# Two-layer adjacency network on one core: five of eight half tiles of the attention scores taken from 96 stacked rows

**Trace summary.** How to read it: one execution, slowest core, us unless ns; L and a number is a source line. 1 busy time by engine, 2 the same in 40 slices (tenths; PEclk the granted TensorE clock), 3 DMA queues, 4 the chain that set the end, 5 groups by cost and what they waited for, 6 DMA issues and landing times.

```text
span 904.3 us, 19975 instructions
## 1 busy us (share of the span) xinstructions
PE 813.0 (90%) x7059; PEld 655.9 (73%) x7059; DVE 676.2 (75%) x1575; ACT 602.7 (67%) x1236; POOL 377.0 (42%) x441
## 2 busy tenths in 40 slices
PE   4999969899999989983499999999999999997993
PEld 4999957677788867763277777778787777775662
DVE  6799849977777776667167777777777777774996
ACT  1677759867566455544277777777777877765674
POOL 5378600000002230007233665656666666644776
PEclk9999989999999999997699999999999999998997
DMA  8000000000000000010000000000000000000112
GB/s 311 1 2 1 1 1 1 0 1 1 1 0 1 1 1 0 1 51 2 0 2 2 3 2 1 0 0 0 0 0 0 0 0 0 1 3 1 47 58 82
DMA packets 5814, 13.10 MB, mean 14 GB/s; under 512 B 897, under 2 KB 2049, under 8 KB 5505
## 3 DMA queue, kind: packets, MB, share of 16 engines
q1 hardware_dynamic: 5760, 12.41, 3.7%
HBM read 8.21 MB, written 4.19 MB: 14 GB/s over the span
## 4 chain that ended last, share of the span: by engine, by line
PE 14%; POOL 12%; issue 10%; DVE 8%; ACT 7%; POOLq 0%; DVEq 0%; ACTq 0%
PE ps L1565 2%; PE ps L1483 2%; PE ps L1504 2%; ACT prob L1235 2%; POOL z L1102 2%; POOL rs L1093 2%; PE ps L1538 2%; POOL X L1129 2%; POOL x L1104 2%; POOL V L1116 2%; ACT probT L1244 2%; ACT z L1216 2%; POOL V L1118 1%; DVE bn L1447 1%; DVE y L1443 1%
## 5 line engine op out<-in xcount | busy, mean ns | idle before, releaser
L687 PE MATMUL ps<-Hhi,WX 128*128 128x512 f32 (+2 forms) x460 | 153.3, 398 | 10.2 <-ACT go_l L731 5.6
L1235 ACT ACTIVATE prob<-ps,negmax 128x256 f32<-128x256 f32 x256 | 100.6, 488 | 24.1 <-DVE negmax L1361 24.0
L687 PEld LDWEIGHTS ps<-Hhi,WX 128*128 128x128 f32 x460 | 87.8, 191 | 35.4 <-ACT go_l L731 12.1
L731 ACT ACTIVATE l_room<-ps,bias 128x512 f32<-128x512 f32 (+2 forms) x98 | 66.0, 673 | 64.7 <-PE ps L687 62.6
L1369 DVE TENSOR_TENSOR probT<-ps,probT 128x512 f16<-128x512 f32 x128 | 82.4, 685 | 35.5 <-ACT probT L1244 35.5
L796 POOL TENSOR_TENSOR Hsum<-Hhi,Hlo 128x512 f32<-128x512 f32 x12 | 18.6, 1572 | 201.3 <-DVE Hlo L784 201.3
L1361 DVE TENSOR_REDUCE negmax<-ps 128x4 f32<-128x1024 f32 x64 | 78.1, 1220 | 23.2 <-PE ps L1538 22.4
L687 PE MATMUL ps<-Hlo,WX 128*128 128x512 f32 (+2 forms) x230 | 90.9, 395 | 0.0
L687 PE MATMUL ps<-hhi_l,WH 128*128 128x512 f32 (+2 forms) x256 | 75.2, 396 | 7.2 <-DVE hhi_l L782 7.2
L1565 PEld LDWEIGHTS ps<-V,probT 128*128 128x128 f16 x2560 | 70.9, 96 | 14.0 <-issue 9.1
L1565 PE MATMUL ps<-V,probT 128*128 128x33 bf16 x2560 | 76.1, 178 | 5.3 <-DVE probT L1369 4.3
(11 more groups left out here) (198 smaller groups left out, 2167.5 us busy)
## 6 DMA issues: line engine op xcount, KB each, us to landing
X<-in_x SPq DMA_DIRECT2D x8, 512.0 KB, 7.9
out<-res SPq DMA_DIRECT2D x16, 256.0 KB, 2.0
W_raw<-in_Wih SPq DMA_DIRECT2D x1, 1024.0 KB, 12.0
W_raw<-in_Whh SPq DMA_DIRECT2D x1, 1024.0 KB, 13.2
l_room<-in_rows SPq DMA_DIRECT2D x1, 576.0 KB, 3.6
adjT<-in_adjT SPq DMA_DIRECT2D x1, 256.0 KB, 2.8
adj_sb<-in_adj SPq DMA_DIRECT2D x1, 256.0 KB, 4.3
l_room<-in_W SPq DMA_DIRECT2D x2, 128.0 KB, 3.3
```

The source lines that it names most:

```text
L687: return nc.tensor.matmul(ps[:, 4 * L + g, 0:N], W[:, w, p - 1, g * P:(g + 1) * P], v, start=start, stop=stop)
L731: a = nc.scalar.activation(buf[dst[g]][:, L, 0:N], ps[:, 4 * L + g, 0:N], ACT.Tanh if g == G else ACT.Sigmoid, bias=bias[:, 4 * (p - 1) + ...
L1235: last = nc.scalar.activation(prob[:, s % 2, h, :], scores(s)[:, h, :], ACT.Exp, bias=negmax[:, s % 2, h:h + 1])
```

**Starting point.**

| what | value |
|---|---|
| median of the executions | 906.0 us |
| the profiled execution, its own time | 906.09 us |
| its span in the trace | 904.3 us |
| busy in the span | PE 813.0 us (90%), DVE 676.2 (75%), ACT 602.7 (67%), POOL 377.0 (42%) |
| busy in the attention's 480 to 820 us | PE 331.24 of 340 us, DVE 263.59, ACT 264.84, POOL 198.75 |
| granted TensorE clock, same stretch | 1.00 |
| share of the DMA engines, same stretch | 0.00 |
| one unit of the attention (start of the same matmul in two units, 642.22 and 665.45 us) | 23.23 us |

**Reference program.**

```python
h = jnp.maximum(_layernorm(x, axis=-1), 0.0)
x = x + _L0_gnn_ref(h, adj, ...)                       # convolutions, LSTMs
h = jnp.maximum(_layernorm(x, axis=-1), 0.0)
x = x + _L1_gnn_ref(h, adj, adj, ...)
# in _L1_gnn_ref, H = 4, hd = 32:
q = (x1 @ Wq).reshape(B, N, H, hd).transpose(0, 2, 1, 3)
k = (x1 @ Wk).reshape(B, N, H, hd).transpose(0, 2, 1, 3)
v = (x1 @ Wv).reshape(B, N, H, hd).transpose(0, 2, 1, 3)
scores = jnp.einsum('bhnd,bhmd->bhnm', q, k) / np.sqrt(hd).astype(np.float32)
scores = jnp.where(adjacency[None, None] > 0, scores, jnp.float32(-1000000000.0))
attn = jax.nn.softmax(scores, axis=-1)
o = jnp.einsum('bhnm,bhmd->bhnd', attn, v)
```

**Change tried.** For each unit SyncE waits until both parts of q and k are there and copies them, head by head, from the 32 partitions of the head to three groups of 32 partitions of two new tiles: 24 DMAs of 32 partitions x 512 fp32 (64 KB) each. ScalarE may overwrite the high part of q only when all 24 of the unit before have landed. Five half tiles of a unit, (1,1), (2,0), (2,1), (3,0) and (3,1), then need one matmul of 96 contraction rows for each head instead of three of 32. TensorE waits for the 24 DMAs once per unit, behind the mask matmuls of (1,1). The new tiles share their memory with buffers of the MLP.

```diff
+STACKED = ((0, 0), (0, 1), (1, 0))
+STACK = len(STACKED)
...
+            stack_ctx = ctx.enter_context(ExitStack())
+            QS = sb("QS", [STACK * HD, HEADS, UW], F32R, stack_ctx)
+            KS = sb("KS", [STACK * HD, HEADS, UW], F32R, stack_ctx)
+            stack_ctx.close()
+            hid = sb("hid", [P, 2, 2, UW], F32, ctx)
+            y3 = sb("y3", [P, 2, UT, D], F32, ctx)
+            z3 = sb("z3", [P, 2, UT, D], F32, ctx)
...
+            stacked = count("stacked", 2 * STACK * HEADS * 16)
...
                 def _(sp):
                     for s in range(2):
                         stored[s].start(sp)
+                    stacked.start(sp)
+                    with sp.Fori(0, UNITS) as unit:
+                        sp.wait_ge(q_lo.sem, q_lo.done(unit))
+                        sp.wait_ge(k_lo.sem, k_lo.done(unit))
+                        sp.wait_ge(s_mm.sem, s_mm.done(unit - 1))
+                        for h in range(HEADS):
+                            rows_h = slice(h * HD, (h + 1) * HD)
+                            for n, (a, c) in enumerate(STACKED):
+                                rows_n = slice(n * HD, (n + 1) * HD)
+                                sp.dma_start(QS[rows_n, h, :].bitcast(F32), q[a][rows_h, :].bitcast(F32)).then_inc(stacked.sem, 16)
+                                sp.dma_start(KS[rows_n, h, :].bitcast(F32), k_[c][rows_h, :].bitcast(F32)).then_inc(stacked.sem, 16)
...
                     def qkv(unit, par):
                         act.wait_ge(q_mm.sem, q_mm.done(unit))
+                        act.wait_ge(stacked.sem, stacked.done(unit - 1))
...
-                        for n, (a, c) in enumerate(((0, 0), (0, 1), (1, 0))):
+                        if 2 * s + half >= 3:
+                            if (s, half) == (1, 1):
+                                pe.wait_ge(stacked.sem, stacked.done(unit))
+                            for bank in range(2):
+                                j = 2 * bank + half
+                                h = head(j)
+                                last = nc.tensor.matmul(scores(s)[:, j, :], QS[:, h, s * P:(s + 1) * P],
+                                                        KS[:, h, b * T:(b + 1) * T], start=False, stop=True)
+                            last.then_inc((s_half if half == 0 else s_mm).sem, 1)
+                            return
+                        for n, (a, c) in enumerate(STACKED):
```

More of the change, by code:

```diff
@@ L1015, in build @@
             v_ones = sem("v_ones")
+            stacked = count("stacked", 2 * STACK * HEADS * 16)
             PS_T, PS_O, PS_G = 4, 6, 7
-            hid = sb("hid", [P, 2, 2, UW], F32, ctx)
-            y3 = sb("y3", [P, 2, UT, D], F32, ctx)
-            z3 = sb("z3", [P, 2, UT, D], F32, ctx)
             res = sb("res", [P, 2, UT, D], F32, ctx)
```

**Forecast.** The prediction took TensorE to set the attention's pace, with SyncE's issuing of copies newly on its path. It summed (6.7 - 1.2 + 1.8) x 16 = 117 us, about 125 with longer landing, and forecast 1028 us, range 990 to 1060.

**Outcome.** The kernel now needs 19.4% more time.

The changed kernel takes 1081.36 us (1080.31 to 1082.55) against 905.54 us before (904.9 to 907.33) beside it: 1.194 times as long, 95% interval [1.192, 1.196]. That is 175.8 us more, 11 us for each of the 16 units, and outside the range that was forecast.

What follows compares the result with a forecast made beforehand.

Steps and rivals of the forecast that it cites:

- the main mechanism: Between k_lo and the fourth half tile's products: 24 DMAs issued in turn by SyncE, landing 6.7 us late in every unit.
- the price of one issue: SyncE's issues of the 24 copies: one every 0.47 us, so the last is issued 10.8 us after the first.
- a gain of 1.2 us: Five stacked half tiles per unit: at most 1.65 us of TensorE time back, 1.2 after the output projection's wait for ScalarE.
- a loss of 1.8 us per unit: TensorE after the wait for copies: the clock falls, and some 3.5 us of work at half clock cost about 1.8 us.
- The landing: End of each copy: 2.0 us after its issue, taken from a 256 KB store; the last about 12.9 us behind k_lo.
- 6.7: Forecast wait per unit in us: last copy lands 12.9 us behind k_lo, while the DMAs have 6.2 us.
- 0.33 was forecast: One half tile on TensorE: six products lasting 0.55 us become two stacked ones of about 0.22 us.
- the gap that the prediction went by: The 9.4 us gap ahead of the first unit's x1 transposes, where the clock fell within 2 us without a matmul.

**Why the prediction was wrong.**

The time was forecast as 1028 us with a range of 990 to 1060, and it is 1081.36 us. (906 us and the 125 us that it forecast as the loss make 1031, not 1028; that slip is not what failed.) The direction was right, and so was the main mechanism, a wait for copies that are issued one after another; the price of one issue was a quarter too small in a place where 23 of it stand in a row, and two smaller terms, a gain of 1.2 us and a loss of 1.8 us per unit, hardly came at all.

**The main cause: 24 issues in a row on one engine, between k_lo and the next use.** TensorE waits 171.1 us in 16 waits for the copies, of 175.8 us lost. The number of issues sets the wait: with half the bytes in the same 24 copies the kernel took 1076.4 us against 1081.4, and with that half moved in 12 copies instead of 24 it took 963.9 us. The traffic loses nothing: with all 24 copies issued, the old products and TensorE waiting for no copy it took 907.7 us, the time of the kernel before. The products lose nothing either: with all stacked products and copies in unit 0 alone it took 912.7 us, of which 11.6 us is unit 0's wait. The Trainium skill, "Perfetto Trace Analysis", section "What 'DMA-bound' means", counts this as a form of its own: the issuing engine's track is solid with DMA slices, and these slices are the generating of descriptors, not the moving of data. The trace agrees: SyncE shows 0.59 us of every 0.63 as an issue, while the DMA engines are busy for under half of the wait (0.38 to 0.52 in windows of 1 us).

**The step that missed: the price of one issue.** The prediction took 0.47 us from loads of weights, which come from device memory, and got 23 x 0.47 = 10.8 us. These copies go from on-chip memory to on-chip memory, and their issues are 0.63 us apart: 23 x 0.63 = 14.5 us, 3.7 us more per unit and 59 us in all. The landing was right at 2.0 us. With 0.63 the same sum for the wait, 6.7 + 3.7 = 10.4 us, is the 10.44 us of the trace. DMAs put into the kernel before showed that neither rows nor bytes make the difference: 32 rows of 2 KB into on-chip memory took 0.46 us per issue from device memory and 0.63 from on-chip memory, and from on-chip memory most issues took 0.59 to 0.62 us whether 16 or 128 rows, 512 B or 2 KB. It needs both ends on the chip: stores from on-chip to device memory took 0.33 us of issue. Had the prediction used 0.63, its sum would have been (10.4 - 1.2 + 1.8) x 16 = 176 us, the measured loss, and that would have been luck, as the next two steps show.

**The gain of 1.2 us per unit did not come.** The half tiles saved more TensorE time than thought, 0.39 us each (0.86 to 0.47 us) where 0.33 was forecast, though two stacked products took 0.33 us and not 0.22. The rest came from a term that the prediction left out, 0.17 us less between the mask and the products (0.31 to 0.14 us): in the kernel before, the weight load of each first 32-row product sat idle for 0.21 us behind the full matmuls. The Trainium skill, "TensorEngine Tiling (Array Packing)", section "Key Properties", says that changing the tiling mode drains TensorE; the 0.21 us and their absence at 96 rows agree. But TensorE busy for 97% of a stretch (331 of 340 us) was not TensorE alone on the path. With all stacked products and copies only in unit 0 the kernel took 912.7 us, of which 11.6 is unit 0's wait, so 0.4 us per unit were won out of 2.0. The rest became waits for VectorE and ScalarE, 2.05 us in one unit where the kernel before has 0.22: 0.99 for the low part of the probabilities, 0.53 for the turned output, 0.53 for y2. The prediction named only the second of these. The first stands behind work of ScalarE and VectorE (exponentials, u, copy, statistics, subtraction) that starts from half tiles which the change leaves alone; which part of it sets the length stays open.

**The loss of 1.8 us per unit to the clock did not come either.** The clock fell, as forecast, though 4.2 us into the 10.4 us wait, where the gap that the prediction went by showed under 2 us, and it stayed at the lower level for 4.1 us of work behind it. That made TensorE's work behind the wait 1.5 us longer (4.83 against 3.32 us for the same matmuls). But with the wait filled with 9.3 us of harmless matmuls, which kept the clock up, the kernel took 1080.2 us instead of 1081.4, for 0.85 us of the 1.5 became a wait for VectorE at once, and the unit shown was 0.28 us shorter. Once its products are cheaper, TensorE has slack of about 1.6 us per unit (2.0 saved, 0.4 won), and the slow clock spent that slack.

**The sum, as it should have been:** from the end of k_lo to the products 16.68 us instead of 6.18, 10.50 more; gain and clock together near 0 (from the products to the next k_lo it takes 17.22 us after and 17.05 before), so (10.50 + 0.17) x 16 = 171 us, and about 4 us more that lie in longer waits of three units (11.3, 11.0 and 13.0 us).

**What to carry to other kernels.**

Count the DMAs of a step and multiply by the issue interval of that kind of DMA, taken from a row with the same source and destination memory; compare it with the gap between producer and consumer before looking at bytes. If a matmul saves time, look at what the same engine waits for a little later in its fixed order: saved time and time lost to a low clock are both real only where no other engine ends the next wait. The width of such slack can be read by running the gain alone, with the data left stale.

**What the runs showed of the hardware.**

- SyncE's issue of a DMA costs by the memories at its two ends, not by size: 591 ns (0.63 us apart) on-chip to on-chip, 421 ns (0.46 apart) device to on-chip, 332 ns for single stores on-chip to device. Three of the 72 issues that were put in for this took 1.35 to 1.53 us; why was not looked into.
- Products of 96 rows start without the 0.21 us idle time of the weight load that those of 32 rows have behind full matmuls; the mask and the products of a half tile then start 0.14 us apart instead of 0.31.
- 24 on-chip copies of 64 KB per 23 us, DMA engines busy for 0.30 of the time, did not lengthen the kernel: 907.69 against 907.71 us.
